# ScalarE takes the magnitude of h ahead of the low copy of the transposed h

### What is the reference?

```python
def fp4_quant_dequant(x):                      # blocks of 16 along the last dim
    scale = max(max(abs(xb)) / 6.0, 1e-12)
    idx = searchsorted(_MID, abs(xb / scale))
    return _GRID[idx] * sign(xb / scale) * scale

def ffn(x, w_gate, w_up, w_down):              # 256 -> 704 -> 256
    xq = fp4_quant_dequant(x)
    h = silu(xq @ fp4_quant_dequant(w_gate).T) * (xq @ fp4_quant_dequant(w_up).T)
    return fp4_quant_dequant(h) @ fp4_quant_dequant(w_down).T

x = x + 0.5 * ffn(layernorm(x), ...)
x = x + mamba2_and_mlp(layernorm(x), ...)
x = x + 0.5 * ffn(layernorm(x), ...)
```

### What was edited?

In step k of a feed-forward part, where ScalarE's list had the low copy of h's first part and then the magnitude of the h of tile k-1, it now has the magnitude and then the low copy. Both exist in one step only in the first part and only for k = 2 to 5: for k below 2 there is no transposed h yet, for k above 5 the magnitude already stands at the head of the list, and in the last feed-forward part the copies are made by other functions. Instructions, buffers and semaphores are the same.

```diff
                 act.wait_ge(x_chain, 3 * (k + 2) + 2)
                 magnitude(act, f_xn[:, par], x_magic[:, par]).then_inc(xabs_ready, 1)
+            if starting and i < base or within(k + 2) and not starting:
+                h_magnitude()
             if not starting:
                 h_low()
-            if starting and i < base or within(k + 2) and not starting:
-                h_magnitude()
             if not starting:
                 x_low()
             others(3)
```

### What does the profiler show before the change?

The page is one execution under the profiler, slowest core; times in us unless marked ns, Lnnn a source line. Parts: engine busy times, 40 slices in busy tenths (PEclk is TensorE's granted clock), DMA queues, the critical chain, the costliest instruction groups (busy, mean ns, idle before and its releaser), DMA issues.

```text
span 300.3 us, 3630 instructions; the slowest of 8 cores (297.0 to 300.3 us)
## 1 busy us (share of the span) xinstructions
PE 229.9 (77%) x1182; PEld 179.6 (60%) x1182; DVE 241.8 (81%) x483; ACT 138.1 (46%) x282; POOL 139.7 (47%) x155
## 2 busy tenths in 40 slices
PE   0039669699998828995839898899979896986975
PEld 0026557577886726673528544467558796964864
DVE  3999999998888985667997996787994458689971
ACT  2235455355663414367803965314454554353632
POOL 2575668575765561331635260575452034316540
PEclk9999658799999996699885999999997999799999
DMA  6996000000000000000000000000000000000001
GB/s 154 307 320 177 0 0 2 2 0 0 2 0 1 2 0 0 0 0 2 0 1 1 0 17 2 0 0 2 0 0 3 0 3 0 0 1 0 2 17 52
DMA packets 8050, 8.07 MB, mean 27 GB/s; under 512 B 2592, under 2 KB 7200, under 8 KB 8032
## 3 DMA queue, kind: packets, MB, share of 16 engines
q1 hardware_dynamic: 7216, 7.06, 8.0%
q10 hardware_dynamic: 816, 0.79, 0.9%
HBM read 7.19 MB, written 0.52 MB: 26 GB/s over the span
## 4 chain that ended last, share of the span: by engine, by line
DVE 42%; PE 25%; issue 10%; POOL 10%; ACT 9%; DMA 2%; SPq 0%; POOLq 0%; DVEq 0%; ACTq 0%
DVE xs_prefix L1121 4%; PE gu L289 4%; PE gu L291 3%; PE gu L290 3%; DVE inv L305 3%; DVE scale L309 2%; DVE amax L585 2%; PE xd L289 2%; DVE h_room L603 2%; DMA X<-in_L_attn_x 2%; DVE w L392 2%; DVE inv L306 2%; PE hT_ps L296 2%; PE xd L291 2%; PE xd L290 2%
## 5 line engine op out<-in xcount | busy, mean ns | idle before, releaser
L289 PE MATMUL gu<-gu_hi,f_xT_hi 128*128 128x512 f32 (+1 forms) x72 | 31.5, 437 | 1.7 <-ACT f_xT_lo L708 1.1
L290 PE MATMUL gu<-gu_lo,f_xT_hi 128*128 128x512 f32 (+1 forms) x72 | 29.4, 409 | 0.0
L291 PE MATMUL gu<-gu_hi,f_xT_lo 128*128 128x512 f32 (+1 forms) x72 | 29.2, 405 | 0.0
L529 POOL TENSOR_TENSOR hq<-h_magic,h_room 128x704 f32<-128x704 bf16 (+1 forms) x12 | 18.2, 1519 | 22.7 <-DVE h_room L628 22.7
L289 PE MATMUL xd<-dn_hi,hT_hi 128*128 128x256 f32 (+1 forms) x60 | 20.3, 339 | 1.8 <-ACT f_xT_lo L708 1.1
L515 POOL TENSOR_TENSOR xq<-x_magic,f_xn 128x256 f32<-128x256 bf16 x12 | 8.7, 721 | 26.5 <-DVE f_xn L620 26.5
L289 PEld LDWEIGHTS gu<-gu_hi,f_xT_hi 128*128 128x128 f32 x72 | 15.1, 209 | 4.8 <-ACT f_xT_lo L708 1.6
L290 PE MATMUL xd<-dn_lo,hT_hi 128*128 128x256 f32 (+1 forms) x60 | 17.9, 298 | 0.0
L291 PE MATMUL xd<-dn_hi,hT_lo 128*128 128x256 f32 (+1 forms) x60 | 17.9, 298 | 0.0
L296 PE MATMUL gu<-ident,wq 128*128 128x128 f32 x24 | 5.8, 388 | 15.2 <-POOL wq L407 14.6
L1121 DVE SCALAR_TENSOR_TENSOR xs_own<-raw,taps,xs_own 128x512 f32<-128x512 f32 x15 | 15.2, 1021 | 2.4 <-ACT raw L1112 2.2
(11 more groups left out here) (288 smaller groups left out, 818.6 us busy)
## 6 DMA issues: line engine op xcount, KB each, us to landing
in_raw<-in_L_attn_in_proj_w SPq DMA_DIRECT2D x1, 1160.0 KB, 12.9
fc_raw<-in_L_attn_fc_w SPq DMA_DIRECT2D x1, 1024.0 KB, 16.4
pj_raw<-in_L_attn_proj_w SPq DMA_DIRECT2D x1, 1024.0 KB, 18.1
X<-in_L_attn_x ACTq DMA_DIRECT2D x3, 256.0 KB, 12.2
w<-in_L_ffn_w_down SPq DMA_DIRECT2D x2, 352.0 KB, 8.7
out_raw<-in_L_attn_out_proj_w SPq DMA_DIRECT2D x1, 512.0 KB, 14.9
out_x<-X SPq DMA_DIRECT2D x4, 128.0 KB, 1.7
w<-in_L_ffn_w_gate SPq DMA_DIRECT2D x1, 384.0 KB, 4.6
```

Of the source, the lines that this page charges most:

```text
L289: pe.matmul(out, w_hi, m_hi, start=start, stop=False, skip_group_check=shared)
L290: pe.matmul(out, w_hi, m_lo, start=False, stop=False, skip_group_check=shared)
L291: return pe.matmul(out, w_lo, m_hi, start=False, stop=stop, skip_group_check=shared)
L529: pool.tensor_tensor(hq[:, odd, cols], h_magic[:, odd, cols], h[:, odd, cols], ALU.subtract)\
```

### How fast was the old version?

| | before |
|---|---|
| time, median of 3 runs | 300.78 us (300.56 to 301.23) |
| the profiled execution: time, span of the slowest core | 301.99 us, 300.3 us |
| spans of the 8 cores | 297.0 to 300.3 us |
| TensorE matmul busy | 229.9 us (77%) |
| VectorE (DVE) busy | 241.8 us (81%) |
| ScalarE (ACT) busy | 138.1 us (46%) |
| GpSimd (POOL) busy | 139.7 us (47%) |
| chain that ended last, by engine | DVE 42%, PE 25%, issue 10%, POOL 10%, ACT 9%, DMA 2% |

### What was expected?

TensorE, nearly always busy, was taken to bound tiles 2 to 5 of the first feed-forward part, the path running on through their residuals. Plus 0.4 us (tile 2) and minus 1.0 us (tiles 3 to 5) gave -0.6: 300.2 us (299.3 to 301.6).

### Faster or slower?

The kernel now needs 1.4% more time.

The changed kernel took 305.4 us (304.3 to 305.6) beside 300.9 us before: ratio 1.014, 95% interval 1.0107 to 1.0173. Timed a second time it took 305.3 us, ratio 1.0118 (1.0064 to 1.0172); the 13 runs of the kernel before that were timed beside it spread from 300.3 to 304.3 us, with a median of 303.0 us, so that the two medians are 2.3 us apart there. The forecast was 300.2 us. Executions in which one half of the chip ran at a lower clock than the other, or which took over 1.5% more than the fastest of their kernel, are left out of the times and ratios here unless all executions are named, and the steps of experiment 6 alone come from one of the second kind (305.2 us).

A forecast was written before the change was run, and what follows sets the result against it.

The forecast's parts named there:

- tile 2 loses 0.4 us: First feed-forward part, tile 2: low copy waits for the late scaled h, down product 0.4 us later: plus 0.4 us.
- tile 3 wins 0.33 us: First feed-forward part, tile 3: magnitude fills ScalarE's gap before the low copy, winning the TensorE wait of 0.33 us.
- tiles 4 and 5 win 0.33 us each: First feed-forward part, tiles 4 and 5: earlier GpSimd subtraction shrinks VectorE's scale, magnitude runs early: 0.33 us won each.
- the strongest way to the other side: First feed-forward part: late scaled h holds up both low copies 0.1 to 0.5 us a tile, 301.6 us; slower: chance 0.23.

The follow-up runs named there:

- experiment 6: The magnitude put ahead of the low copy in step 3 alone, against the kernel before: ratio 0.9968 (0.9915 to 1.0022), median 300.6 us.

### Why was the prediction wrong?

The forecast was 300.2 us (299.3 to 301.6), faster by 0.6 us. Measured: 305.4 us, slower by 1.4% (interval 1.07 to 1.73%), and 1.2% when timed again. The loss has two parts: about 1 us of waits on every core, which the first paragraph explains, and the larger rest in TensorE's clock behind them, which is located but only in part explained.

**The main cause of the waits.** With the low copy of h ahead, the way from one down product to the next went round TensorE and ScalarE alone, 8.6 us a tile; VectorE's scaling of h lay beside it. With the magnitude ahead, the low copy waits for the magnitude and this for VectorE's scaled h, so the ring runs from the down product over the residual, the maxima, the clamp, the reciprocal, the scaled h, the magnitude and the low copy back to TensorE: 9.24 us a tile, as the clamp is held for 1.43 us instead of 0.19 us by a GpSimd subtraction of 1.43 us that starts with it. TensorE waits 1.12 us in it. With the four subtractions moved behind those steps and the same new order, the tiles came 8.00, 8.02 and 8.01 us apart and the kernel took 299.4 us (ratio 0.9958, 0.9917 to 0.9999), and with the subtractions moved in the old order 8.97, 8.64 and 8.37 us (ratio 1.0003, 0.9958 to 1.0047). So the loss in these steps is the new order together with that subtraction, and neither alone. From the scaled h of step 2 to the residual of tile 4 it comes to 44.5 - 43.5 = 1.0 us on the mean core: step 2 lost 0.8 us (with the subtractions moved as well), step 3 won 0.9 us, steps 4 and 5 lost 0.6 and 0.7 us, and the next won 0.1 us.

**Step "tile 2 loses 0.4 us, as the scaled h comes later than the low copy could start": right in kind, too small.** In step 2 the low copy did wait for the scaled h. Most cores lost 0.5 us (5.3 us from the scaled h to the residual, where 4.8 us were); but on 2 of 8 the 2.09 us in which TensorE waited for the low copy were followed by a clock of 0.5, under which the down product ran, and these lost nearly 2 us (6.6 and 6.8 us). The mean is 0.8 us.

**Step "tile 3 wins 0.33 us, as the magnitude fills a gap of ScalarE": right, and larger than said.** The residual of step 3 came 8.01 us after the one before it instead of 8.94 us. Not all of that is the filled gap: with the magnitude ahead in step 3 alone it was 8.42 us, and with the magnitude ahead in step 2 alone step 3 won back 0.55 us (8.39 us) in its old order.

**Step "tiles 4 and 5 win 0.33 us each, as GpSimd's earlier subtraction lets VectorE's scale shrink": this step failed.** It was half right: the second scale did shrink, from 0.9 to 0.13 us. But the subtraction, come forward, fell on the clamp two instructions earlier, and held it for all of its 1.43 us. The two steps lost 0.61 and 0.66 us. The prediction followed only the instruction that had been hit before, and did not lay the whole moved GpSimd timeline beside VectorE's. It also took the scaled h to be early in every step from 3 on. The other case stood in it as the strongest way to the other side (the scaled h as late as TensorE's subtraction, both low copies held up by 0.1 to 0.5 us a tile, 301.6 us). In steps 4 and 5 this is what happened, by more than was said and for a reason that it did not name, the held clamp.

**The step that was missing: what the lateness does to the clock.** Of 4.5 us, 1.0 us is the first part on the mean core. Behind it the same instructions took about 1.1 us more on the mean core (299.9 - 297.8 less the 1.0), and much more on the slowest: 303.7 us against 299.0 us. Most of the 1.1 us lies in one stretch of the scan at about 191 to 203 us, which takes a core 12.4 us at full clock and 14.0 to 15.4 us where the clock falls: it fell there on 1 of 8 cores before and on 4 and 5 of 8 in the two profiled runs of the changed kernel (mean 12.6, 13.5 and 13.7 us). On the slowest core of the profile the clock fell to 0.54 and 0.61, each a mean over 4 us, in a stretch of the scan in which TensorE was never idle, and matmuls of 1.07 and 1.13 us took 1.97 and 2.08 us; on a core of 298.2 us the same matmuls ran at 1.00. Cores over 300.5 us were 22 of 464 before and 17 of 56 after. That lateness alone can do part of this to the slowest core is shown: with the old order and one VectorE reduction more, the mean core took 0.9 us more, no more than it was late, and the slowest 2.5 us more (ratio 1.0067, 1.0027 to 1.0107). The Trainium skill, "TensorE: Matmul & The Clock Gate", section "What's actually happening", says that the chip's look at TensorE's activity runs freely and does not start with the kernel; the traces agree in so far as the same lull (2.81 us busy in 4) was followed, some 6 us later, by a clock of 0.50 on one core and not on another. Whether that lull set it off is not shown.

**What stays open.** Why the changed kernel pays more behind the first part than one that is equally late. With VectorE's scaling of h in step 7 of the first part cut from 44 blocks to 4, some 0.7 us less, the new order took 303.5 us and the old one 301.4 us, 2.1 us apart: between the 1.5 us that would have spoken for the time of arrival and the 4 us that would have spoken for the rhythm of the steps before. Over all ten executions of each, the medians were only 0.6 us apart. Both may act, and how large the extra loss is stays open too: when the changed kernel was timed again, its median stood 2.3 us above that of the kernel before, and not 4.5 us.

### What carries over to other kernels?

Before an instruction is put ahead of another in an engine's list, ask what the one put ahead waits for: everything behind it now waits for that as well, and a chain that lay beside the path can close into a ring with it. When a gain moves another engine's work in time, lay its whole list beside the instructions that it can hold, not only beside the one that it held before; here the move from one instruction to another two places earlier turned 0.8 us of nearly harmless stretch into 1.2 us on the path. And where the metric is the slowest of many cores, look at the mean core too: the 1 us that can be explained by waits was a quarter of what was measured.

### What did the runs show of the hardware?

- A VectorE clamp of 60 numbers per partition (`tensor_scalar`, fp32, in SBUF) took 0.19 us alone and 1.43 us when a GpSimd `tensor_tensor` of 1.43 us had started 0.04 us ahead of it; when the clamp was already running and the GpSimd instruction started within it, the `tensor_scalar` two places on (0.13 us alone) took 0.91 us and ended with it. So it is held until the GpSimd instruction ends. A `tensor_reduce` of 704 numbers that ran within four such subtractions was not stretched (0.89 us, and 0.88 us without), while four `tensor_scalar` of 256 numbers there took 5.88 us and not 3.71 us. The Trainium skill, "SBUF — State Buffer", section "Who interferes with whom", says that VectorE in a mode that uses both ports and GpSimd exclude each other for a whole instruction; this trace agrees.
- Where a low-clock stretch fell in the same program made a difference of 1.3 to 1.5 us between cores of one run: at 58 to 60 us, in matmuls with slack behind them (granted clock 0.50, that is 1.2 of 2.4 GHz), or at 62 to 66 us, in the down product, behind a wait of 2.09 us at full clock. There the matmuls followed each other in 0.21 us instead of 0.12 us.
- Eight cores with the same program differ by up to 6 us in one run (298.2 to 303.9 us). The two fastest had the highest granted clock (0.948) and the slowest the lowest (0.910), though not strictly in step: 299.8 us at 0.915 and 303.4 us at 0.916.
